# The experts' down product of a perceiver kernel as three products of split operands

**Profiler page.** How to read it: one execution, slowest core, us unless ns; L and a number is a source line. 1 busy time by engine, 2 the same in 40 slices (tenths; PEclk the granted TensorE clock), 3 DMA queues, 4 the chain that set the end, 5 groups by cost and what they waited for, 6 DMA issues and landing times.

```text
span 1010.2 us, 38856 instructions
## 1 busy us (share of the span) xinstructions
PE 915.6 (91%) x15864; PEld 744.6 (74%) x15894; DVE 642.6 (64%) x1718; ACT 434.0 (43%) x1150; POOL 361.8 (36%) x602
## 2 busy tenths in 40 slices
PE   4899899989847889999999999999878889999998
PEld 3777677877633678888888888888646568999976
DVE  5788688887795376667666766676577282233226
ACT  1322223322364555556555655565553313333331
POOL 6232213322198063333342232224056214555530
PEclk9999899999767999999999999999988799999999
DMA  7002400000001011111111111110056001222216
GB/s 252 24 24 60 142 4 3 5 4 4 3 0 48 2 49 50 50 50 50 55 69 70 51 49 50 50 49 3 2 193 261 22 17 61 72 70 73 75 57 241
DMA packets 29901, 60.92 MB, mean 60 GB/s; under 512 B 6000, under 2 KB 22480, under 8 KB 26416
## 3 DMA queue, kind: packets, MB, share of 16 engines
q1 hardware_dynamic: 25136, 48.00, 13.6%
q0 software_dynamic: 3744, 10.23, 3.0%
q10 hardware_dynamic: 864, 0.36, 0.2%
HBM read 49.27 MB, written 9.31 MB: 58 GB/s over the span
## 4 chain that ended last, share of the span: by engine, by line
PE 74%; issue 9%; DVE 8%; ACT 4%; POOL 3%; DVEq 1%; DMA 0%; ACTq 0%; another core or an unknown queue 0%; POOLq 0%
PE psum L827 13%; PE psum L1589 7%; PE psum L1600 7%; PE psum L903 7%; PE psum L261 5%; PE psum L234 4%; PE psum L300 3%; PE psum L890 3%; PE psum L1468 3%; PE psum L276 3%; PE psum L291 3%; PE psum L918 3%; ACT x_p L987 2%; PE psum L742 2%; PE psum L869 1%
## 5 line engine op out<-in xcount | busy, mean ns | idle before, releaser
L987 ACT ACTIVATE x_p<-x_s,x_nmax 128x257 f32<-128x257 f32 x256 | 127.5, 500 | 98.9 <-DVE x_nmax L1020 98.9
L1051 DVE COPY x_pT<-psum 128x512 f32<-128x512 f32 x128 | 88.2, 689 | 55.8 <-PE psum L903 53.9
L1020 DVE CUSTOM_DVE_ANT_0 x_s<-psum,x_mask 128x257 f32<-128x257 f32 x256 | 94.3, 423 | 41.2 <-PE psum L890 40.5
L1076 POOL TENSOR_TENSOR x_ctx1l<-x_ctx,x_ctx1h 128x2064 fp32r<-128x2064 f32 x8 | 36.8, 4601 | 144.1 <-ACT x_ctx1h L770 144.1
L903 PE MATMUL psum<-ident,x_p 128*128 128x128 f32 x512 | 80.0, 279 | 5.6 <-ACT x_p L987 1.8
L1650 DVE TENSOR_TENSOR me_out<-psum,me_eb 128x256 f32<-128x256 f32 x39 | 16.6, 425 | 91.0 <-PE psum L1600 91.0
L1600 PE MATMUL psum<-me_w,me_out 128*128 x312 | 73.6, 379 | 0.0
L903 PEld LDWEIGHTS psum<-ident,x_p 128*128 128x128 f32 x512 | 57.9, 141 | 17.1 <-ACT x_p L987 15.6
L918 PEld LDWEIGHTS psum<-x_v,x_pT 128*32 128x32 f32 x4096 | 47.7, 112 | 29.5 <-DVE x_pT L1051 18.5
L1076 POOL TENSOR_TENSOR x_ctx0l<-x_ctx,x_ctx0h 128x2064 fp32r<-128x2064 f32 x7 | 32.2, 4603 | 103.0 <-ACT x_ctx0h L770 103.0
L1005 DVE TENSOR_SCALAR x_k<-psum,x_bk 128x258 f32<-128x258 f32 x128 | 57.6, 481 | 13.1 <-PE psum L827 13.1
(11 more groups left out here) (284 smaller groups left out, 2535.1 us busy)
## 6 DMA issues: line engine op xcount, KB each, us to landing
x_ctx<-in_ctx SPq DMA_DIRECT2D x16, 1032.0 KB, 4.9
me_w<-in_moe_w SPq DMA_DIRECT2D x8, 1024.0 KB, 12.2
me_got<-moe_outs SPq DMA_DIRECT2D x8, 512.0 KB, 8.2
x_mask<-in_mask SPq DMA_DIRECT2D x16, 128.5 KB, 4.6
x<-in_x SPq DMA_DIRECT2D x4, 512.0 KB, 8.3
sm_cT<-in_ctx SPq DMA_DIRECT2D x16, 128.0 KB, 2.5
moe_rows<-me_xn SPq DMA_DIRECT2D x4, 512.0 KB, 6.0
me_ws<-in_moe_ws SPq DMA_DIRECT2D x1, 1024.0 KB, 4.8
```

The costliest lines, as they stand in the source:

```text
L987: nc.scalar.activation(x1_p[:, n, :], x1_s[:, rg, :], ACT.Exp, bias=x1_nmax[:, par, n:n + 1], scale=-1.0, accum_out=x1_sum[:, par, n:n + 1 ...
L1020: nc.vector.tensor_tensor_reduce(out=x1_s[:, rg, :], in0=psum[:, 2 + rg, 0:SK], in1=x1_mask[par][:, b, :], scale=1.0, scalar=-2 * MASKED, ...
L1051: nc.vector.tensor_copy(x1_pT[:, c].rearrange("p r k s -> p (r k s)"), psum[:, 6, :]).then_inc(x1["pT_ready"], 1)
L1076: eng.tensor_tensor(low[:], x1_ctx[:], high[:].bitcast(F32), ALU.subtract).then_inc(x1["ctx_split"], 1)
```

**Starting point.**

| | us |
|---|---|
| median of 3 runs | 1005.84 |
| lowest, highest run | 1001.86, 1007.35 |
| profiled execution | 1011.99 |
| its span in the trace | 1010.2 |
| PE busy | 915.6 (91%) |
| DVE busy | 642.6 (64%) |
| ACT busy | 434.0 (43%) |
| POOL busy | 361.8 (36%) |

**Reference program.**

```python
    def _L1_ffn_ref(hidden, router_w, router_b, sw1, sb1, sw2, sb2, rw1, rb1, rw2, rb2):
        ...
        router_probs = jax.nn.softmax(router_logits, axis=-1)
        topk_probs, topk_idx = jax.lax.top_k(router_probs, TOP_K)
        weights = jnp.zeros_like(router_probs).at[jnp.arange(T)[:, None], topk_idx].add(topk_probs)
        sh = jax.nn.gelu(flat @ sw1 + sb1, approximate=False)
        shared_out = (sh @ sw2 + sb2) / N_SHARED
        h1 = jax.nn.gelu(jnp.einsum('td,edh->teh', flat, rw1) + rb1[None], approximate=False)
        expert_out = jnp.einsum('teh,ehd->ted', h1, rw2) + rb2[None]
        mixed = jnp.einsum('ted,te->td', expert_out, weights)
        return (shared_out + mixed).reshape(b, s, d)
```

**Patch.** The down product of a slot becomes three products of split operands, as exact does them. W2 of all experts is split once: down_high writes the high parts to a new tile me_w2h (ACT, in two calls of four experts), down_low writes the low parts over W2 in me_w (DVE, in two calls). me_w2h takes the place of me_xn for experts 0 to 3 and new space for experts 4 to 7, so that the second call of down_high waits until me_xn has been stored. Gelu's result is split per slot: ACT copies 128x512 from me_hT to me_hTh, DVE writes the rest over me_hT (me_hTl). me_hTh lies in the second half of me_h, so that ACT waits once for the shared down products. PE waits for s_h_split instead of s_h_ready. In DVE's loop the bias of slot i - 1 now comes ahead of the split of slot i, and the W1 copy for slot i + 1 ahead of both.

```diff
+        W2_ORDER = [*range(E // 2, E), *range(E // 2)]
+
+        def down_high(act, part):
+            act.wait_ge(me["experts_loaded"], 16 * (E + 2))
+            if part > 0:
+                act.wait_ge(me["rows_written"], 16 * NG)
+            for e in W2_ORDER[part * E // 2:(part + 1) * E // 2]:
+                nc.scalar.activation(me_w2h[:, e, :], me_w[:, e, 1, :], ACT.Copy).then_inc(me["w2_high"], 1)
+
+        def down_low(dve, part):
+            for n in range(part * E // 2, (part + 1) * E // 2):
+                e = W2_ORDER[n]
+                dve.wait_ge(me["w2_high"], n + 1)
+                nc.vector.tensor_tensor(me_w2l[:, e, 1, :], me_w[:, e, 1, :], me_w2h[:, e, :].bitcast(F32),
+                                        ALU.subtract).then_inc(me["w2_split"], 1)
...
@@ slot_tensor
-                    ready(pe, "s_h_ready", i)
+                    if i == 1:
+                        pe.wait_ge(me["w2_split"], E)
+                    pe.wait_ge(me["s_h_split"], i)
...
-                        w = me_w[:, bass.ds(own, 1), 1, m * D:(m + 1) * D].rearrange("p e c -> p (e c)")
-                        mm = nc.tensor.matmul(psum[:, 6 + (i - 1) % 2, 0:D], me_hT[:, (i - 1) % 2, m, :], w, start=(m == 0), stop=(m == HM - 1))
+                        cols = slice(m * D, (m + 1) * D)
+                        w = [me_w2h[:, bass.ds(own, 1), cols].rearrange("p e c -> p (e c)"),
+                             me_w2l[:, bass.ds(own, 1), 1, cols].rearrange("p e c -> p (e c)")]
+                        mm = exact(psum[:, 6 + (i - 1) % 2, 0:D], parts([v[:, (i - 1) % 2, m, :] for v in (me_hTh, me_hTl)], w),
+                                   m == 0, m == HM - 1)
@@ slot_scalar
                 ins.then_inc(me["s_h_ready"], 1)
+                if i == 0:
+                    ready(act, "down_done", NG // 2)
+                ready(act, "s_h_ready", i + 1)
+                nc.scalar.activation(me_hTh[:, i % 2], me_hT[:, i % 2], ACT.Copy).then_inc(me["s_h_high"], 1)
@@ slot_vector
             experts = [up_weights(0), up_weights(1)]
+            down_low(dve, 1)
             shared_vector(dve, [1])
-            for i in range(SLOTS):
-                e = experts[i % 2]
-                if i + 2 < SLOTS:
-                    experts[i % 2] = up_weights(i + 2)
-                ready(dve, "y_done", i + 1)
...
+            for i in range(SLOTS + 1):
+                e = experts[(i - 1) % 2]
+                if i + 1 < SLOTS and i > 0:
+                    experts[(i - 1) % 2] = up_weights(i + 1)
+                if i > 0:
+                    ready(dve, "y_done", i)
...
+                    nc.vector.tensor_tensor(me_y[:, (i - 1) % SB, :], psum[:, 6 + (i - 1) % 2, 0:D], b, ALU.add).then_inc(me["y_ready"], 1)
+                if i < SLOTS:
+                    dve.wait_ge(me["s_h_high"], i + 1)
+                    nc.vector.tensor_tensor(me_hTl[:, i % 2], me_hT[:, i % 2], me_hTh[:, i % 2].bitcast(F32),
+                                            ALU.subtract).then_inc(me["s_h_split"], 1)
@@ block.scalar
             for v in range(PAIRS):
                 moe_take(act, NG - 2, v)
+            down_high(act, 0)
             shared_scalar(act, [0])
...
             nc.scalar.preload_act_table(ACT.Gelu)
+            down_high(act, 1)
             shared_scalar(act, [1])
@@ block.vector
             mix_vector(dve)
+            down_low(dve, 0)
             moe_gates(dve)
```

More of the change, by code:

```diff
@@ L1296, in build @@
         me = {s: sem(f"moe1_{s}") for s in (
-            "weights_loaded", "experts_loaded", "logits_read", "exp_ready", "slots_ready", "rows_written", "stored", "mixed")}
+            "weights_loaded", "experts_loaded", "w2_high", "w2_split", "s_h_high", "s_h_split", "logits_read", "exp_ready", "slots_ready", "rows_written", "stored", "mixed")}
         used = {"norm_ready": "norm_ready", "xT_done": "qT_done", "xT_ready": "qT_ready", "up_done": "exponent_ready", "h_ready": "magic_ready", "down_done": "out_done", "acc_ready": "x_updated", "x_biased": "x_biased", "up_w_ready": "scaled", "s_h_ready": "q_ready", "s_up_done": "amax_ready"}
@@ L1640, in slot_vector @@
             experts = [up_weights(0), up_weights(1)]
+            down_low(dve, 1)
             shared_vector(dve, [1])
-            for i in range(SLOTS):
-                e = experts[i % 2]
-                if i + 2 < SLOTS:
-                    experts[i % 2] = up_weights(i + 2)
-                ready(dve, "y_done", i + 1)
[L1647 to L1650, removed]
+            for i in range(SLOTS + 1):
[4 more added lines that the diff above has]
+                    ready(dve, "y_done", i)
+                    if i > SB:
+                        dve.wait_ge(y_stored[(i - 1) % SB], 16 * ((i - 1) // SB))
+                    b = me_eb2[:, bass.ds(e, 1), :].rearrange("p e c -> p (e c)")
+                    nc.vector.tensor_tensor(me_y[:, (i - 1) % SB, :], psum[:, 6 + (i - 1) % 2, 0:D], b, ALU.add).then_inc(me["y_ready"], 1)
[3 more added lines that the diff above has]
+                                            ALU.subtract).then_inc(me["s_h_split"], 1)
         def mix_experts(dve, tokens):
@@ L1792, in build @@
             me_xT = scratch("me_xT", [P, KC, NT * P])
-            me_xn = scratch("me_xn", [P, NT, D])
+            me_xw = scratch("me_xw", [P, E, HM * D])
+            me_xn = me_xw[:, 0:E // 2].rearrange("p e (m c) -> p (e m) c", c=D)
             me_w = scratch("me_w", [P, E, 2, 1024])
@@ L1830, in build @@
             me_got = scratch("me_got", [P, TOP, NT, D])
+        with Scratch() as scratch:
+            scratch("me_r0", [P, SB * D + 2 * KC * P + 4 * HID])
+            me_hTl = scratch("me_hTl", [P, 2, HM, P], F32R)
+            scratch("me_r1", [P, SB * D + HM * TG * P + 2 * TG * P])
+            me_hTh = scratch("me_hTh", [P, 2, HM, P], F32R)
+            scratch("me_r2", [P, KC * NT * P])
+            me_w2h = scratch("me_w2h", [P, E, HM * D], F32R)
+            me_w2l = scratch("me_w2l", [P, E, 2, 1024], F32R)
         block = ctx.enter_context(nc.Block())
```

**Estimate beforehand.** PE was taken to bound the slots, its sequencer after the change. The loop's 9.1 us less 0.14 at the start gave 9.0, less 1.2 at the end 7.8: 1005.84 to 998.0 us, range 995 to 1001 (8 in 10: 993 to 1008).

**Outcome.** The edit saved 0.69% of the run time.

The changed kernel took 1000.35 us (median of 16 runs, 995.50 to 1005.69), the kernel before on the same chip 1008.51 us (16 runs, 1001.86 to 1015.36). The ratio is 0.9931, 95% interval 0.9907 to 0.9954: faster by 0.69%, about 7.0 us (the two medians are 8.2 us apart). The forecast was 7.8 us off its own base, 0.78%.

What follows compares the result with a forecast made beforehand.

Steps and rivals of the forecast that it cites:

- PE's work: Down product of a slot: 12 fp32r matmuls at 0.119, 1.43 us instead of 1.73, a gain of 0.30 us a slot.
- The handover: Up product's end through Gelu, ACT's high copy and DVE's subtraction to PE's release: 3.29 us instead of 1.84.
- The sequencer: PE's queue behind the split wait: 6.93 us for two slots, period 3.47, binding just over PE's 3.43; chance 0.48.
- 12 products x 0.09: Sequencer's issue of a slot's down product: twelve fp32r products at 0.09 us each, within the 6.93 us for two slots.
- the full price: Rival: sequencer at 0.13 us a product in the slots, period 3.70, gain -0.3, about 1006 us; chance 0.12.
- first rival: PE sets the slots' pace, with a cheaper sequencer or shared register steps: period 3.43 or 3.31, 992.4 to 996.6 us; chance 0.12.
- "slower" rival: Slots at 0.15 a product, or 0.13 with a later low part: period 3.83, 1010.6 us, deciding from 0.125; chance 0.16.
- Busy PE below 50 of 50: Sign in the slots' 50 us stretches: PE less than fully busy if its sequencer binds.
- The idle time before the up product's load: Sign of the sequencer: PE idle ahead of the up product's weight load, put down to issue or PE's sequencer.
- The weights' split: One-time W2 split before the slots: ACT two lots of 4.2 us, DVE eight subtractions of 1.22 us, nearly all hidden.
- The start: First slots: DVE's second lot of weight subtractions makes the first down product 0.45 us late; 0.14 us charged.
- The end: After the last up product: the last down product waits for its split, shared_up at 5.3 instead of 4.13, loss 1.2 us.

Runs made afterwards that it cites:

- e1: The changed kernel with the next slot's expert number read before the wait for the split, not after the down product: 998.87 us, ratio 0.9884 to the kernel before.
- e3: The changed kernel with two products instead of three (8 matmuls a slot), same split, waits and order: span 996.7 us, period 3.483 us.
- e6: The changed kernel with every slot's down product taking expert 0's weights at a fixed address, expert number still read: 1010.61 us, period 3.434 us.
- e2: The changed kernel with the next expert number read twice after each down product: 1014.57 us, ratio 1.0067 to the kernel before, period 3.851 us.
- e4: The kernel before plus the one-time split of W2 alone, slots still four float32 products (reading the low parts): 1010.64 us, ratio 1.0014.
- after: The changed kernel, here its first profiled execution: 999.8 us, span 998.0; timed ratio 0.9931 to the kernel before.
- after, again: A second profiled execution of the changed kernel, nothing altered: 1012.04 us, span 1010.2, period 3.529 us.
- e7: The changed kernel with the early expert read, and shared_up's first column block computed before the last split's wait: 998.95 us, ratio 0.9886; repeated at 0.9852.
- before: The kernel without the change, here its first profiled execution: 1011.99 us, span 1010.2, period 3.732 us.
- e5: The changed kernel without DVE's subtraction in each slot, the high part standing in for the low in the third product: 997.06 us, period 3.434 us.

**Why the prediction was right.**

**PE's work.** Forecast 12 x 0.119 = 1.43 us: measured 1.43 to 1.44, spacing 0.12, with register addresses too. The Trainium skill (TensorE: Matmul & The Clock Gate, Back-to-back issue gap) gives 262 cycles, 109 ns, for 256 columns, as the gap of a matmul by itself. This kernel's fp32r matmuls do not show it: an estimate from that figure puts e1's period at 3.31, and it is 3.433.

**The handover.** Forecast 3.26 us to the low part's end (3.29 with PE's 0.03), measured 3.21 (878.51 to 881.72). High copy 0.630 and subtraction 0.692, as forecast.

**The sequencer.** It binds, as forecast; the period is 3.489 on average where 3.47 was given. The loop gained 35 x (3.732 - 3.489) = 8.5 us instead of 9.1. The missing 0.6 us are the five slots of 3.61 to 3.73, which no term of the prediction has; without them the period would be 3.46, just under the forecast. What makes every seventh read slow is open.

**Right sum, wrong reason.** That the period came out at 3.47 is in part luck. The term "12 products x 0.09" does not stand. There are eight register steps, not twelve, and they are 0.13 us apart, which the prediction had listed as the sign of the full price. 8 x 0.13 = 1.04 happens to be near 12 x 0.09 = 1.08. The first rival's "shares register steps between products" was true, its consequence (a period of 3.43) was not. The price belongs to the register step with what follows it, not to the matmul: leaving out the second matmul at an address just computed made the steps no shorter (e3), and leaving out the steps with all twelve matmuls kept gave PE's pace (e6). Nor did halving the loads and matmuls behind a step make it cheaper. Had I counted twelve steps at 0.13, I would have forecast no gain; had I counted eight at 0.09, PE's pace. By its own sum the "slower" rival also begins at 0.128 a product, not at 0.125.

**Signs that hardly showed.** "Busy PE below 50 of 50" failed in the first window and gave 49.90 in the second. The idle time before the up product's load is named in two slots only, 0.21 and 0.24 us, those with the slowest reads. Both signs became plain when the bind was made 0.36 us harder (e2) or PE's work shorter (e3). With 0.05 us of bind the sign is the stretched up product.

**The weights' split.** DVE's form took 1.21 us, forecast 1.22:

```profile
L1574 DVE TENSOR_TENSOR me_w2l<-me_w,me_w2h x8: 1210/1211/1742, 786.2 to 827.8; 128x1024 fp32r<-128x1024 f32 x8
```

The hiding held (e4), and ahead of it DVE still waited for PE:

```profile
786.21 5.67 DVE L1574 TENSOR_TENSOR me_w2l<-me_w,me_w2h 128x1024 fp32r<-128x1024 f32 x4
...
797.55 0.29 DVE L1376 TENSOR_TENSOR me_pr<-psum,me_rb 128x128 f32<-128x128 f32 x1 [5.67 <-PE psum L1350]
```

**The start.** Forecast 0.14 us lost, first trace 0.93. This 0.93 comes with the clock, not with the second half of the weights' split: the fourth slot began 16.1 to 19.0 us after the list in kernels with the split, 16.6 and 17.3 in those without. In the first trace one up product took 3.46 us instead of the 1.89 or 2.02 of others, after PE had waited 2.56 us for the gathered rows, and the granted clock in it was 0.62:

```profile
826.32 3.46 PE L1605 MATMUL psum<-me_in,me_sb 128*128 128x128 f32 x16 [0.58 <-ACT me_in L1632]
```

```profile
827.00:830.00 3.00, 2.99 (x17) 2.75 (x16) 3.00 (x6) 0.00 (x0) 2.69 (x2) 0.62 0.31 92
```

Four of the fourteen traces have such a first up product (*after*, *after, again*, e2 and the first of e7), and they are the four whose fourth slot began 18.0 us or more after the list; the other eight with the split lie between 16.1 and 16.9. All four are kernels with the split, but with two traces without it (and eight with it that are undisturbed), no run shows whether the split makes the fall of the clock more likely. Where it did not fall, the start cost nothing that can be told from the scatter of the kernel before.

**The end.** Forecast 5.3 instead of 4.13, a loss of 1.2; by the same count it measured 5.18 (the table's column starts 0.16 earlier), a loss of 1.05, with this hole ahead of the last down product (forecast about 1.5):

```profile
965.21 0.38 PE L827 MATMUL psum<-me_w2h,me_hTh 128*128 x1 [1.33 <-DVE me_hTl L1680]
```

**Sum.** -8.5 + 0.9 + 1.05 = -6.5 us in the traces, -7.0 by the ratio of runs, -7.8 forecast. Of the 1.3 us between -6.5 and -7.8, 0.6 are the slow reads and 0.8 the clock at the start; the end gave 0.1 back.

**What to carry to other kernels.**

A wait just before matmuls with computed addresses takes away the sequencer's head start; what stands behind it (register steps, a value read for the next pass) is then on the path, and should stand ahead of the wait if it can. Here that was worth 3.489 - 3.433 us a slot. Count the register steps in the trace, not the matmuls, and price the step by the spacing of one that was just released. A full engine in the busy table is no proof that it binds: take some of its work away, and see whether the period follows.

**What the runs showed that was not expected.**

POOL became slower beside DVE. "POOL with 2.0 is as before" was wrong: its scatter, an indirect DMA issue, took 0.99 us a slot before and takes 1.44 in the changed kernel. The groups by line on POOL, 850 to 955 us (count, busy us, mean ns, idle before), of before, of after and of e5, in which only the subtraction is gone:

```profile
L1677 POOL DMA_INDIRECT moe_outs<-me_out,me_goal x28 | 27.7, 991 | 41.0 <-DVE me_out L1650 41.0
```

```profile
L1708 POOL DMA_INDIRECT moe_outs<-me_out,me_goal x31 | 44.6, 1440 | 23.8 <-DVE me_out L1677 23.8
```

```profile
L1704 POOL DMA_INDIRECT moe_outs<-me_out,me_goal x31 | 30.6, 987 | 36.3 <-DVE me_out L1677 36.3
```

From these alone it looks as if the subtraction were what slows the issue. e3, where the phases lie differently, says more:

```profile
880.22 0.99 POOL L1708 DMA_INDIRECT moe_outs<-me_out,me_goal  x1 [0.67 <-DVE me_out L1677]
880.47 0.69 DVE L1680 TENSOR_TENSOR me_hTl<-me_out,me_hTh 128x512 fp32r<-128x512 f32 x1 [0.53 <-ACT me_hTh L1651]
881.22 0.69 DVE L1662 COPY me_sh<-me_w 128x1024 f32 x1
881.51 1.24 POOL L1699 DMA_INDIRECT me_in<-moe_rows,me_token  x1 [0.30 <-issue]
```

The scatter has the whole subtraction beside it and takes 0.99, since it had started first. The gather starts while the copy of W1 runs and takes 1.24 instead of 0.97; it ends 0.84 us after the copy. That holds throughout: in the slots of all traces, an issue that starts with 0.18 us or more of a DVE subtraction or copy still to run ends 0.82 to 0.89 us after that instruction does (27 times beside the copy in e3, over 300 times beside the subtraction in all), and 165 scatters that started up to 0.5 us ahead of a subtraction or copy, or with it, took 0.97 to 1.00. So it is the order of the starts that counts, not the kind of instruction: something near the start of the issue waits until a DVE instruction that is already running has ended. What that is, no run shows.

The other way round, POOL's additions (L1285) and DVE's weight subtractions lengthened each other. In every trace with the split the two subtractions beside the additions took 1.74 us each and the next two 1.21, and one addition took 1.70 instead of its median of 0.77:

```profile
L1285 POOL TENSOR_TENSOR x<-x,me_b x16: 718/770/1703, 748.8 to 786.8; 128x256 f32<-128x256 f32 x16
```

It costs nothing in this kernel, since POOL still waits 23.8 us of 105 ahead of the scatter.
